# Attention maxima turned on TensorE and sent from ScalarE's queue, value matmuls moved behind the second query half, last batch and phase change reordered

## What was changed

- Maxima: instead of a VectorE transpose, a store to DRAM and a load, both from SyncE's queue, the 128x16 block is transposed by TensorE into the first score bank, copied by ScalarE into `mT`, and sent by two DMAs that ScalarE issues itself.
- `pv` of the unit before now stands behind the second half of the query projection, ahead of the maxima's transpose (batches but the last).
- ScalarE splits the next batch's context after the exponentials of its step, not before; GpSimd computes its low part in place of VectorE. ScalarE also applies the layer norm, VectorE did before. Keys go from the bank to their split with no buffer between, and the scale goes into the exponential.
- SyncE: the second half of x is loaded one step later, behind the context's second half; the second keys' load moves from step 0 to step 2 (batches but the last).
- The last batch has its own order, and the first tile of phase two runs all products with the high weights before it waits for the low ones.

```diff
# tensor engine
+            def maxima_t(b, s):
+                pe.wait_ge(mxlo_ok, unit(b, s) + 1)
+                nc.tensor.transpose(sc[0][0:2 * TC * G, 0:P], mx[:, s % 2].rearrange("p h c -> p (h c)").bitcast(F32),
+                                    ident[:]).then_inc(mt_full, 1)
...
-                    if u1:
+                    if u1 and last:
                         pv(*u1)
-                    if s == XT_STEP and not last:
+                    if last:
+                        scores_t(b, s, 0)
+                        scores_t(b, s, 1)
+                        if s < XT_STEP:
+                            q_proj(b, s + AHEAD, 1)
+                        else:
+                            o_half(0, 0, (s - XT_STEP) // 2, pj, (2 * (s % 2) + 1,))
+                        if n1:
+                            maxima_t(*n1)
...
+                        scores_t(b, s, 2)
+                        scores_t(b, s, 3)
+                        continue
+                    if s == XT_STEP:
                         x_transpose(b + 1, 2)
                         x_transpose(b + 1, 3)
                     elif s < XT_STEP:
                         q_proj(b, s + AHEAD, 1)
-                    elif not last:
+                    else:
                         q_proj(b + 1, s - XT_STEP, 1)
+                    if u1:
+                        pv(*u1)
+                    maxima_t(*n1)
                     scores_t(b, s, 0)
                     scores_t(b, s, 1)
...
# first tile of phase two
+                if first:
+                    pe.wait_ge(x2hi_ok, 2)
+                    for g in range(N_F):
+                        if g >= 1:
+                            pe.wait_ge(x1_ok, g)
+                        base_group(g, ((HI, HI),))
+                    pe.wait_ge(x2lo_ok, 2)
+                    for g in range(N_F):
+                        base_group(g, ((LO, HI),))
...
# scalar engine
+            def maxima_out(b, s):
+                at = s % 2
+                if not (isinstance(b, int) and b == 0 and s < 2):
+                    act.wait_ge(m_ld[at], 2 * DMA * (4 * b + s // 2))
+                act.wait_ge(mt_full, unit(b, s) + 1)
+                nc.scalar.activation(mT[0:2 * TC * G, at, :], sc[0][0:2 * TC * G, 0:P], ACT.Copy).then_inc(mt_ok, 1)
+                act.wait_ge(mt_ok, unit(b, s) + 1)
+                for h in (HI, LO):
+                    act.dma_start(Qstack[ROWS + h:ROWS + h + 1, s % AHEAD, :, :].bitcast(F32)
+                                  .rearrange("o g (c t) -> o (g c) t", c=TC),
+                                  mT[TC * G * h:TC * G * (h + 1), at, :]).then_inc(m_ld[at], DMA)
...
-                    if s < 2 and not last:
-                        ctx_hi(b + 1, s)
...
                     for q in q_made(b, s, last):
                         q_hi(*q)
-                    for f in range(E_FILLS):
-                        exps(b, s, f)
+                    if n1:
+                        maxima_out(*n1)
+                    if not last:
+                        exps(b, s, 0)
+                        exps(b, s, 1)
+                    exps(b, s, 2)
+                    exps(b, s, 3)
+                    if s < 2 and not last:
+                        ctx_hi(b + 1, s)
+                    if s == 3 and not last:
+                        for c in range(TC):
+                            x_apply(b + 1, c)
...
# sync engine
-                    if s == 0:
+                    if s == (0 if last else 2):
                         keys_in(b, 1)
...
                         sp.wait_ge(pj_full, pj_x(b, X_FILLS - 1) + 1)
-                        load_x(b + 1)
+                        load_x(b + 1, 0)
                     if s == 1 and not last:
                         sp.wait_ge(kv_full, KV_FILLS * (b + 1))
                         load_ctx(b + 1, 1)
+                        load_x(b + 1, 1)
...
-                    if n1:
-                        maxima_out(*n1)
                     if u1:
                         store_y(*u1)
-                    if n1:
-                        maxima_in(*n1)
...
# gpsimd
                     add_chunks(b, s, 0)
                     add_chunks(b, s, 1)
+                    if s < 2 and not last:
+                        ctx_lo(b + 1, s)
...
# vector engine
-                dve.wait_ge(mxlo_ok, u + 1)
-                nc.vector.transpose(mxT[:, at, :], mx[:, at, :].bitcast(F32)).then_inc(mxt_ok, 1)
...
-                    if s == 2 and not last:
-                        for c in range(TC):
-                            ln_stats(b + 1, c)
-                    if s == 3 and not last:
-                        for c in range(TC):
-                            ln_apply(b + 1, c)
-                    if s < 2 and not last:
-                        ctx_lo(b + 1, s)
+                    if s in (2, 3) and not last:
+                        ln_stats(b + 1, s - 2)
...
             normalise(0, 0)
+            y_out(B - 1, NKV - 1)
             wb_lo(1)
+            x2_lo(0, 0)
+            wb_lo(2)
             x1_plus_bias(0, 0)
-            y_out(B - 1, NKV - 1)
-            wb_lo(2)
-            x2_lo(0, 0)
             wb_lo(3)
```

More of the change, by code:

```diff
@@ L105, in build @@
         k_dram = nc.dram_tensor("k_scratch", (2, P, 2, T), F32, kind="Internal").ap()
-        m_dram = nc.dram_tensor("m_scratch", (2, P, 32), F32, kind="Internal").ap()
         W1 = sb_split(ctx_, "W1", [P, KC, D])
@@ L124, in build @@
         rstd = sb(ctx_, "rstd", [P, TC])
+        minus = sb(ctx_, "minus", [P, TC])
+        nmean = sb(ctx_, "nmean", [P, TC])
+        shift = sb(ctx_, "shift", [P, TC])
         negmax = sb(ctx_, "negmax", [P, 2, 2, G])
@@ L133, in build @@
         xb = sb(phase, "xb", [P, TC, D])
-        Kfull = sb(phase, "Kfull", [P, T])
         Khl = sb(phase, "Khl", [P, 2, 2, T], F32R)
@@ L142, in build @@
         V = sb(phase, "V", [P, TC, KV])
-        mx = sb(phase, "mx", [P, 2, 32], F32R)
-        mxT = sb(phase, "mxT", [P, 2, 32])
+        mT = sb(phase, "mT", [P, 2, P])
+        mx = sb(phase, "mx", [P, 2, 2, TC * G], F32R)
         phase.close()
@@ L222, in build @@
         max_ok = sem("max_ok")
-        mxhi_ok, mxlo_ok, mxt_ok = sem("mxhi_ok"), sem("mxlo_ok"), sem("mxt_ok")
-        m_st = [sem("m_st0"), sem("m_st1")]
+        mxhi_ok, mxlo_ok = sem("mxhi_ok"), sem("mxlo_ok")
+        mt_full, mt_ok = sem("mt_full"), sem("mt_ok")
         m_ld = [sem("m_ld0"), sem("m_ld1")]
@@ L233, in build @@
         qhi_ok = sem("qhi_ok")
-        khi_ok, klo_ok = sem("khi_ok"), sem("klo_ok")
+        khi_ok = sem("khi_ok")
         xhi_ok = sem("xhi_ok")
@@ L238, in build @@
         veps_ok = sem("veps_ok")
+        nmean_ok = sem("nmean_ok")
+        shift_ok = sem("shift_ok")
         rstd_ok = sem("rstd_ok")
@@ L322, in load_wkv, with load_x @@
                 sp.dma_start(Wkv[RAW][:, :, cols], wkv[:, :, cols]).then_inc(wkv_ld[v], DMA)
-            def load_x(b):
-                for c in range(TC):
-                    sp.dma_start(xb[:, c, :], x[b][c * P:(c + 1) * P, :]).then_inc(x_ld[c], DMA)
-            load_x(0)
+            def load_x(b, c):
+                sp.dma_start(xb[:, c, :], x[b][c * P:(c + 1) * P, :]).then_inc(x_ld[c], DMA)
+            for c in range(TC):
+                load_x(0, c)
             load_w1(wq, 0, wq_ld)
@@ L372, in queries_in @@
                         .then_inc(qs_ld[pair % 2], DMA)
[L374 to L386, removed]
             def store_y(b, s):
@@ L462, in batch @@
                         load_wo(1)
-                        sp.wait_ge(klo_ok, 2 * B)
+                        sp.wait_ge(kv_free, KV_FILLS * (B - 1) + 2)
                         for n in range(2):
@@ L518, in _ @@
             pool.wait_ge(one_ok, 2)
-            nc.gpsimd.memset(mx[:].bitcast(F32), 0.0).then_inc(one_ok, 1)
+            nc.gpsimd.memset(minus[:], -1.0).then_inc(one_ok, 1)
             nc.gpsimd.memset(nhalf[:], -0.5).then_inc(nh_ok, 1)
@@ L531, in rstd_of, with shift_of, ctx_lo @@
                 nc.gpsimd.tensor_tensor(rstd[:], veps[:], nhalf[:], ALU.pow).then_inc(rstd_ok, 1)
+            def shift_of(n):
+                if not (isinstance(n, int) and n == 0):
+                    pool.wait_ge(xn_ok, TC * n)
+                nc.gpsimd.tensor_tensor(nmean[:], mv[:, :, 0], minus[:], ALU.mult).then_inc(nmean_ok, 1)
+                pool.wait_ge(nmean_ok, n + 1)
+                pool.wait_ge(rstd_ok, n + 1)
+                nc.gpsimd.tensor_tensor(shift[:], nmean[:], rstd[:], ALU.mult).then_inc(shift_ok, 1)
+            def ctx_lo(b, h):
+                k = slice(h * KC // 2, (h + 1) * KC // 2)
+                pool.wait_ge(ctxhi_ok, 2 * b + h + 1)
+                nc.gpsimd.tensor_tensor(ctxb[LO][:, k, :], ctxb[RAW][:, k, :], ctxb[HI][:, k, :].bitcast(F32),
+                                        ALU.subtract).then_inc(ctxlo_ok, 1)
             def add_chunks(b, s, pair):
@@ L547, in _ @@
             rstd_of(0)
+            pool.wait_ge(one_ok, 3)
+            shift_of(0)
```

(74 more changed lines are left out.)

15 lines of the change are left out of this document (4 added, 11 removed).

## What the kernel has to compute

```python
# B, T, D = 8, 256, 1024; 32 query heads, 8 key/value heads, head width 32, all float32
def attn(query, ctx):
    Q, K, V = query @ Wq + bq, ctx @ Wk + bk, ctx @ Wv + bv      # split into heads
    w = softmax(einsum('bhgqd,bhkd->bhgqk', Q, K) / sqrt(32))
    return einsum('bhgqk,bhkd->bhgqd', w, V) @ Wo + bo
def ffn(x):                                                      # 8 LoRA experts, top 2
    weights, selected = top_k(x @ gate_w.T, 2)
    w_full = one_hot(selected) * softmax(weights)                # summed over the two
    return x @ base_w.T + base_b + 2 * lora(x, lora_A, lora_B, w_full)
x = x + tanh(g_xattn) * attn(layernorm(x), ctx)
x = x + tanh(g_ffn) * ffn(layernorm(x))
```

## Where the time went without the edit

| | |
|---|---|
| time, median of 3 runs | 1132.37 us (1129.99 to 1133.74) |
| profiled execution, its span | 1134.0 us, 1132.4 us |
| TensorE matmuls busy | 999.5 us, 88% |
| VectorE, ScalarE, GpSimd busy | 692.1, 272.7, 214.7 us |
| mean granted TensorE clock | 0.942 |

### Its profile

How to read it: one execution, slowest core, us unless ns; L and a number is a source line. 1 busy time by engine, 2 the same in 40 slices (tenths; PEclk the granted TensorE clock), 3 DMA queues, 4 the chain that set the end, 5 groups by cost and what they waited for, 6 DMA issues and landing times.

```text
span 1132.4 us, 19188 instructions
## 1 busy us (share of the span) xinstructions
PE 999.5 (88%) x6992; PEld 870.0 (77%) x6992; DVE 692.1 (61%) x1310; ACT 272.7 (24%) x481; POOL 214.7 (19%) x198
## 2 busy tenths in 40 slices
PE   7789788699698798789789688799999999999998
PEld 7677577577677677678678555699999999999997
DVE  5577477487586586586586576945455445445453
ACT  4133223233233233232333334310011001100000
POOL 3332222133232132132232233100000000000000
PEclk8989889889899899899899798899999999999999
DMA  8534523524434534443442665211112122111110
GB/s 307 155 114 115 160 78 105 168 79 127 146 86 127 153 92 109 151 121 83 150 129 75 202 166 190 110 57 56 56 56 74 58 75 71 56 56 56 56 38 38
DMA packets 116351, 121.74 MB, mean 108 GB/s; under 512 B 21088, under 2 KB 107232, under 8 KB 115808
## 3 DMA queue, kind: packets, MB, share of 16 engines
q1 hardware_dynamic: 116320, 121.31, 35.6%
HBM read 82.48 MB, written 38.80 MB: 107 GB/s over the span
## 4 chain that ended last, share of the span: by engine, by line
PE 53%; DMA 17%; DVE 14%; SPq 9%; issue 4%; ACT 1%; POOL 1%; DVEq 0%; ACTq 0%
PE sc L698 14%; PE pj L805 12%; PE pj L633 8%; DMA Qstack<-q_scratch 6%; PE kvb L805 6%; DVE rsum L1057 5%; DMA q_scratch<-Qhl 5%; PE sc L649 4%; DMA ctxb_raw<-ctxT 3%; SPq L383 3%; DVE negmax L1034 2%; SPq L370 2%; PE tb L661 2%; PE pvb L674 2%; PE pj L821 1%
## 5 line engine op out<-in xcount | busy, mean ns | idle before, releaser
L539 POOL TENSOR_TENSOR psum_k<-probT 128x512 f32<-128x512 f32 x128 | 174.6, 1368 | 437.8 <-ACT probT L865 437.0
L1034 DVE TENSOR_REDUCE negmax<-sc 128x2 f32<-128x512 f32 x256 | 164.7, 684 | 141.6 <-PE sc L649 141.3
L633 PE MATMUL pj<-xnT,W_hi 128*128 128x256 f32 x1024 | 210.6, 304 | 12.4 <-DVE xnT L1026 10.6
L633 PEld LDWEIGHTS pj<-xnT,W_hi 128*128 128x128 f32 x1024 | 172.2, 207 | 37.5 <-issue 21.4
L865 ACT ACTIVATE probT<-tb 128x512 f32<-128x512 f32 x256 | 138.6, 595 | 76.0 <-PE tb L661 75.4
L698 PE MATMUL sc<-W_hi,yhl 128*128 128x512 f32 x480 | 154.6, 398 | 0.0
L633 PE MATMUL pj<-xnT,W_lo 128*128 128x256 f32 x512 | 152.2, 297 | 0.0
L661 PE MATMUL tb<-Qstack,Kstack 98*128 98x512 f32 x256 | 89.7, 429 | 60.9 <-ACT probT L865 51.8
L805 PE MATMUL pj<-Wb_hi,x2T 128*128 128x386 f32 x512 | 136.5, 342 | 0.0
L649 PE MATMUL sc<-Kstack,Qstack 96*128 96x256 f32 x512 | 95.2, 310 | 35.0 <-DMA Qstack<-q_scratch 31.3
L649 PEld LDWEIGHTS sc<-Kstack,Qstack 96*128 96x128 f32 x512 | 82.7, 212 | 48.8 <-issue 33.5
(11 more groups left out here) (116 smaller groups left out, 1440.5 us busy)
## 6 DMA issues: line engine op xcount, KB each, us to landing
Qstack<-q_scratch SPq DMA_DIRECT2D x96, 256.0 KB, 4.1
q_scratch<-Qhl SPq DMA_DIRECT2D x64, 256.0 KB, 2.5
xb<-x SPq DMA_DIRECT2D x16, 512.0 KB, 6.4
ctxb_raw<-ctxT SPq DMA_DIRECT2D x16, 512.0 KB, 4.9
yT_scratch<-y_sb SPq DMA_DIRECT2D x64, 128.0 KB, 2.1
yraw<-yT_scratch SPq DMA_DIRECT2D x16, 512.0 KB, 4.7
x<-x SPq DMA_DIRECT2D x16, 512.0 KB, 3.4
out<-x SPq DMA_DIRECT2D x16, 512.0 KB, 2.6
```

The lines of the kernel that those rows point to most:

```text
L539: nc.gpsimd.tensor_tensor(psum_k[:, g, :], probT[:, s % 2, 0, g, :], probT[:, s % 2, 1, g, :], ALU.add).then_inc(pk_ok, 1)
L633: last = nc.tensor.matmul(pj[m % 2][:, 0:T], W1[w][:, k, m * P:(m + 1) * P], xnT[:, h, k, :], start=k == 0 and w == HI and h == HI, stop=k ...
L1034: nc.vector.tensor_reduce(negmax[:, s % 2, qc, 2 * pair:2 * pair + 2], sc[f % 2][:].rearrange("p (g k) -> p g k", g=2), axis=AX.X, op=ALU.max,
```

## Measured

Run time went up by 0.52%.

The changed kernel takes 1140.19 us (median of 14 runs, 1133.82 to 1145.7) against 1132.57 us for the kernel before (14 runs, 1127.66 to 1140.69). The ratio is 1.0052, with a 95% interval of 1.0030 to 1.0073: slower by half a per cent, where 1066 us had been forecast.

The account below looks back on a forecast made before the run. TensorE was taken to bound the kernel, losing time in phase one to waits from ScalarE's and SyncE's fixed orders. 1132 - 85 gained + 20 charged = 1067 us; predicted 1066 us, range 1036 to 1096, chance of faster 0.93.

Parts of the forecast that it names:

- The stall behind the context's load: Phase one, once a batch: exponentials queue behind ScalarE's context split; removing seven saves 49 us, plus 14 us of slow clock.
- The value matmuls come later: Phase one: with them VectorE's division and the queries' low part come later, so only 8 of 31.3 us query waits return.
- Two DMA issues on ScalarE: Ahead of the exponentials: most hides under a piece of key and value projection; charged 0.15 us a unit, 10 us.
- The way to a slower kernel that the prediction named: Copy and issues delay exponentials every unit; second score pair waits 1.6 us 64 times, 102 us; 1150 us, slower chance 0.04.
- 64 transposes of the maxima on TensorE: TensorE, phase one: transposes and their semaphores add an estimated 0.15 us each, 10 us.
- The long wait for maxima: TensorE's one long wait for maxima, 8.4 us, goes as their blocking load leaves SyncE's queue.
- the phase change: Start of phase two: high products start before the low parts are there, saving 6 of 7.53 us.

## Afterwards

### Why the prediction was wrong

It said 1066 us (1036 to 1096) with a chance of 0.93 for faster; the kernel took 1140.2 us against 1132.6 before, slower by a ratio of 1.0052 (1.0030 to 1.0073).

**The main cause is the place of the value matmuls.** Put behind the second query half, they lengthen a loop that spans two units: value matmuls, VectorE's division (1.77 us) and the queries' low part behind it, the issue of the store of y on SyncE (0.36 us), the queries' store to DRAM (2.6 us) and load from it (4.6 to 5.2 us), the scores of two units on, both query halves, value matmuls. The trace of the changed kernel with the two DMA issues of the maxima moved from ahead of ScalarE's four exponentials to behind the first two shows that loop closed, 18.0 us for two units that hold 2 x 7.8 us of TensorE work, and the second query half puts 1.42 us into it. Moved alone in the kernel before, the value matmuls cost 49.7 us (1180.4 against 1130.7). Put back alone in the changed kernel they give 21 us (1118.8 against 1140.2), enough to make it faster than the kernel before, and with ScalarE's issues out of the way 65 us (1090.7 against 1155.6). With both edits, the value matmuls back and the issues moved, the time lies inside the predicted range.

These four kernels show how it hides behind a second limit, ScalarE's two DMA issues (times in us):

| value matmuls | the two issues ahead of all exponentials | the two issues behind the first pair |
|---|---|---|
| behind the second query half | 1140.2 (the changed kernel) | 1155.6 |
| ahead of it | 1118.8 | 1090.7 |

Step by step:

- *The stall behind the context's load goes, 7 x 7.0 us and 7 x 2 us of slow clock.* Right in the trace: the distance between two units that held it went from 16.8 to 9.0 us, 7.8 a batch in the six batches after the first, and in the first batch the first unit's sums came 4.5 us earlier (60.5 against 65.0 us). But its worth in the total was overstated. With only the context's split moved behind the exponentials, in the kernel before, only 19 us came back (1114.6 us), since waits for DMAs on SyncE's queue, which the stall had covered, came out: those for queries went from 31.3 to 50.2 us, those for maxima, a kind that the whole change removes, from 9.1 to 21.1.
- *The value matmuls come later, so only 8 of the 31.3 us of waits for queries are gained.* This is the step that failed. The move was booked as a smaller gain, when it is a cost on a closed loop, which had to be added up around the whole loop. In the changed kernel the waits for queries did fall, to 8.9 us, more than forecast, but by luck: ScalarE's issues held each unit to 8.8 us, nearly long enough for the loop. With plain units back at 7.8 us these waits came to 35.7 us.
- *Two DMA issues on ScalarE cost 0.15 us a unit, 10 us.* Mis-sized: it was 1.0 us in a plain unit, which went from 7.8 to 8.8 us, and TensorE waited 26.4 us in 50 waits. Moving the issues behind the first pair of exponentials gives 28 us once the value matmuls are back in place (1090.7 against 1118.8); with them late it gives nothing and costs 15 us. The way to a slower kernel that the prediction named was this one, with 102 us; the trace has a quarter of that in waits.
- *64 transposes of the maxima on TensorE, 0.15 us each, 10 us.* Overstated: with the two issues moved behind the first pair of exponentials, a plain unit with its transpose took 7.80 us, against 7.78 before.
- *The layer norm is not in the sum at all.* Its second statistics moved a step later and its application to ScalarE. The waits for it of the transposes of x rose from 5.1 to 28.2 us, with a granted clock of 0.74 in the 6.5 us behind a wait of 3.79. Both statistics moved back to their step gave 10 us (1130.5 us). The layer norm put back on VectorE wasn't tried.
- *The load of the second half of a batch's keys, moved from step 0 to step 2, is not in the sum either.* The waits for keys rose from 3.1 to 14.2 us, 11.8 of them in one wait a batch that the kernel before doesn't have. The once-a-batch waits came to 27.8 us with the two issues moved, to 20.3 us with the value matmuls put back as well, and to 1.0 us with the value matmuls put back alone; the kernels with the load in its old place have none. Putting this load back alone wasn't tried, so its price in the total is open.
- *The long wait for maxima (8.4 us) and the phase change (6 of 7.53 us).* Right: from the last unit before the last batch to the end, 507.1 us became 495.6, 11.5 us less where 14.4 were forecast. The longest wait for maxima was 1.5 us, and the first product of phase two waited 0.80 us; 2.8 us came out later in that phase, in a wait for VectorE's `low`, which the kernel before doesn't have.

Why the changed kernel got slower when the issues were eased alone is only partly shown. The loop's length didn't change. The 50 waits of half a microsecond went, 25.5 of 26.4 us, and the waits for queries took their place, 35.7 us against 8.9. On top of that came the once-a-batch wait for the second half of the keys, 27.8 us in seven against 11.8, and the layer norm, 35.6 us against 28.2; all waits of TensorE came to 138 us against 111. That the wait for keys, 16 us more, is what makes the 15 us is argued, not shown. The granted clock from 60 to 690 us also fell, from 0.94 to 0.91. The Trainium skill, in TensorE: Matmul & The Clock Gate, section HAM oscillation — how this bites in real kernels, describes a kernel in which waits for a DMA between short stretches of matmuls put TensorE back to its lower clock each time. The trace agrees in part: the granted clock was 0.74 in the 6.6 us behind a wait of 3.54 us for keys, and 0.60 in the 7.3 us behind one of 4.85 us, which was for the layer norm and not for a DMA, but in the changed kernel it was 1.00 in the 6.7 us behind a wait of 1.37 us for keys. How much of the 15 us is the clock isn't separated.

### What to carry to other kernels

Before an instruction group is moved in a pipelined loop, follow its result all the way round, through the other engines and DRAM, until it comes back to the same place, and add that loop up: whatever the group is put behind is added to it in every round. A stall that is taken away is worth only the slack to the next loop, so price it by that loop's length and not by its own. And where two limits lie within a microsecond of each other, here 8.8 us a unit and 18.0 us a pair, test both edits together, as each alone can show nothing or even a loss.

### What the runs showed of the hardware

The two DMA issues of the maxima took 1.30 us on ScalarE's queue, and the same two took 1.33 us on SyncE's. Issuing them from SyncE made the kernel slower still (1169.4 us against 1140.2): waits for queries and keys came to 65.2 us against 23.1. The Trainium skill, in DMA: Bandwidth & Descriptors, section Issuing engines are not separate DMA queues, says that another issuing engine saves only the time of the issue. The trace agrees as far as plain units go, which fell from 8.8 to 7.8 us when the issues left ScalarE.

A tiny VectorE instruction can wait for a GpSimd one inside its own duration. The cast of the maxima takes 0.17 us by itself, and in the run with the value matmuls ahead of the second query half and the two issues behind the first exponentials one took 1.89 us beside the context's low part on GpSimd. The two timelines of that run:

```profile
369.69 2.39 POOL L528 TENSOR_TENSOR ctxb_lo<-ctxb_raw,ctxb_hi 128x1024 fp32r<-128x1024 f32 x1 [1.35 <-ACT ctxb_hi L936]
```

```profile
370.22 1.89 DVE L1118 CAST mx<-negmax 128x8 fp32r<-128x8 f32 x1
372.15 0.17 DVE L1120 TENSOR_TENSOR mx<-negmax,mx 128x8 fp32r<-128x8 f32 x1
```

Both end within 0.03 us of each other (372.08 and 372.11). In the changed kernel 14 of the 64 casts took 0.89 to 1.25 us, and each of them ended 0.02 to 0.04 us behind one of GpSimd's 14 low parts of the context; the mean of the 64 went from 171 ns in the kernel before to 343 ns. The Trainium skill, in SBUF — State Buffer, section Who interferes with whom, names a lock that VectorE in some modes and GpSimd take in turn for whole instructions; the trace agrees. It adds up to 11 us of VectorE time in those 14 casts, and was no part of the forecast.
